# B rows of the next image but one put in front of the turned v in TensorE's order

## The chip, the cores and the metric

The kernel runs on one core of one Trainium2 chip. The metric is the device time of one execution in microseconds (us), the median over several executions.

## What is computed

The input x is four images of 32 x 32 tokens with 64 channels. Each image passes a group norm, a state-space block that scans the image in four directions, an attention of its 1024 tokens over themselves, and a mixture of eight experts of which the best two count. Cut to what matters:

```python
x = x + ssm(_gn(x))            # w_in, depthwise conv, silu, 4 scans, norm, gate, w_out
t = _to_tokens(x)
t = t + _L1_attn_ref(_ln_t(t)) # softmax(v v^T) v, with v = layer norm of t
t = t + _L1_ffn_ref(_ln_t(t))  # router, top 2 of 8 experts

# in the state-space block, for every direction
x_dbl = x_flat @ w_xproj
dts, Bp, Cp = split(x_dbl)
delta = softplus(dts @ w_dt + b_dt)
h = h * exp(delta * A) + (delta * u) * Bp
y = einsum('gdn,gn->gd', h, Cp)
```

## The kernel before

The kernel works image by image, with four engines and PSUM tiles pA, pB, pC and pD of 128 partitions by 1024 columns. Every engine has a program of its own, and the order in it is written out by hand; semaphores tie the engines together. A first stage brings the fronts (projection, convolution, gates) of all four images and the state-space block of image 0. Then comes `step(b, more)`: the attention and the experts of image b, woven with the state-space block of image b + 1. The passes b = 0 and b = 1 are a hardware loop with more = True; they also prepare image b + 2. The pass b = 2 (more = False) and the attention and experts of the last image follow as straight code.

The names that the change touches, all in TensorE's program:

- `b0_rows(b, pA)` (recorded at L581, `pA<-xa,w_b`): two matmuls of 512 columns each, whose result is B of the first state, on all 128 partitions, for image b. In float32 each matmul appears as two in the trace. VectorE reads it once, in `scan_inputs` (L1108): db = delta x pA. Ahead of it stands a wait on `c_copied`: ScalarE must have copied the earlier contents of pA (`states`, L400 and L401).
- `keys(b)` (L788, `pB<-ident,v`): eight transposes of the normalised tokens v1. It waits for VectorE's `v1_ready` (L1245). From pB ScalarE makes the high parts of the keys (L449, L451) and VectorE the low parts (L1255), four each; the scores of the attention (L802, L803) wait for these low parts.
- `experts(b, hh)` (L863) and `experts_tokens(b, hh)` (L871, L875): the expert sums, and their way back to tokens, which VectorE's `finished` (L1317) reads.
- `scores(b, units)` (L802, L803), `count(b + 1, True)` (L697) and `attended` (L812): the first work of the next pass. `count` waits for VectorE's `dead` (L1104).

VectorE's order around the end of a pass is: `norm1(b + 1)` ending in v1 (L1245), `softplus_ln` (L1092), `keys` (L1255), `finished` (L1317), `softplus` (L1099 to L1104), `scan_inputs` (db, L1108), the inputs of the scans, and, in the next pass, the scans. ScalarE's is: `layer_norm`, `experts` (L486), `keys` (L449, L451), then the weights (L458) of the next pass. In the first stage ScalarE's order is `front(3)` (L356, L360), `keys(0)`, a table load, then the weights. VectorE's there is `keys(0)`, then `scan_inputs(1, pA)`.

Of the kernel before, what the change touches and what calls it, by code (L numbers as in the profile page):

```python
# [33 lines left out]
def hybrid_block(nc, x, w_in, conv_w, conv_b, w_xproj, w_dt, b_dt, A_log, D_param, ln_w, ln_b, w_out,  # L34
# [4 lines left out]
    with ExitStack() as ctx:  # L39
# [3 lines left out]
        def pb(name, shape):  # L43
            return ctx.enter_context(nc.psum_tensor(name, shape, F32))

        def sem(name):
            return ctx.enter_context(nc.semaphore(name))
# [115 lines left out]
        pA, pB, pC, pD = (pb(n, [P, L]) for n in ("pA", "pB", "pC", "pD"))  # L163
# [19 lines left out]
        s = {n: sem(n) for n in names}  # L183
# [27 lines left out]
        def of(t, b):  # L211
            return t[:, bass.ds(b, 1), :].rearrange("d o l -> d (o l)")
# [365 lines left out]
        def _(pe):  # L578
            def rows(dst, lhsT, src, start=True, stop=True):
                for hh in range(2):  # L580
                    last = pe.matmul(dst[:, half(hh)], lhsT, src[:, half(hh)], start=start, stop=stop)  # L581
                return last
# [91 lines left out]
            def front(b):  # L674
                front_pairs(b)
                front_rest(b)

            def delta_rows(b, p):
                rows(p, w_delta[:], of(xa, b)).then_inc(s["dt_made"], 1)
# [4 lines left out]
            def b0_rows(b, p):  # L684
                rows(p, w_b0[:], of(xa, b)).then_inc(s["b0_made"], 1)
# [5 lines left out]
            def count(b, beside):  # L691
                pe.wait_ge(s["dead_ready"], b + 1)
                if beside:
                    pe.wait_ge(s["keys_low"], 4 * b)
                else:
                    pe.wait_ge(s["c_copied"], b + 1)
                pe.matmul(pB[:, 0:1], mean_d[:], dead[:], start=True, stop=True).then_inc(s["dead_counted"], 1)  # L697

            def sum_rows(b):
                pe.wait_ge(s["db_ready"], b + 1)  # L700
                pe.wait_ge(s["live_read"], 2 * b + 2)
                pe.wait_ge(s["bcp_ready"], b + 1)
                for hh in range(2):
                    of_c = pe.matmul(pA[:, half(hh)], first_row[32:32 + NS, :], c16[:, half(hh)], start=True, stop=True)  # L704
                    of_s = pe.matmul(pB[:, half(hh)], rest[:], bcp[:, half(hh)], start=True, stop=True)
                of_c.then_inc(s["c0_made"], 1)
                of_s.then_inc(s["s_made"], 1)
# [32 lines left out]
            def directions(b, ks):  # L740
                for k in ks:
                    if k == 0:
                        pe.wait_ge(s["q_ready"], b + 1)
                    if k % 2 == 0:
                        pe.wait_ge(s["g_ready"], 4 * b + k + 1)
                    else:
                        pe.wait_ge(s["g_turned"], 2 * b + k // 2 + 1)
                    last = direction(k, k == 0, image_order)
                    if k == 3:
                        last.then_inc(s["dir_made"], 1)  # L750

            def direct(b):
                for hh in range(2):
                    pe.wait_ge(s["y_ready"], 2 * b + hh + 1)
                    pe.matmul(pB[:, half(hh)], center[:], yw[:, half(hh)], start=False,  # L755
                              stop=True).then_inc(s["yc_made"], 1)
# [26 lines left out]
            def keys(b):  # L783
                for j in range(J):
                    if j % (J // 2) == 0:
                        pe.wait_ge(s["v1_ready"], 2 * b + j // (J // 2) + 1)
                        pe.sem_inc(s["pe_seen"], 1)
                    last = pe.transpose(pB[:, j * P:j * P + P], v1[:, j, :], ident[:])  # L788
                    if j in (J // 2 - 1, J - 1):
                        last.then_inc(s["t1_made"], 1)  # L790

            def scores(b, units):
                for m, hh in units:
                    u = UNIT_ORDER.index((m, hh))
                    if u < 3:
                        pe.wait_ge(s["keys_low"], 4 * b + 2 + 2 * hh)
                    if u >= 2:
                        pe.wait_ge(s["probs_ready"], UNITS * b + u - 1)
                    own = keys_hl[:, m * P:m * P + P]
                    bank = pD[:, half(u % 2)]  # L800

                    pe.matmul(bank, own, keys_hl[:, half(hh)], start=True, stop=False)  # L802
                    pe.matmul(bank, own, keys_lh[:, half(hh)], start=False, stop=True).then_inc(s["sc_made"], 1)  # L803

            def attended(b, first, end):
                for m in range(first, end):
                    if m == 0:
                        pe.wait_ge(s["x_done"], b + 1)
                    pe.wait_ge(s["probs_ready"], UNITS * b + UNIT_ORDER.index((m, 1)) + 1)
                    pe.sem_inc(s["pe_seen"], 1)  # L810
                    for hh in range(2):
                        last = pe.matmul(pC[hh * C:hh * C + C, 0:HALF], v1[:, m, 0:C], probs[:, m, half(hh)],  # L812
                                         start=m == 0, stop=m == J - 1)
                    if m == J - 1:
                        last.then_inc(s["att_made"], 1)

            def attended_tokens(b):
                pe.wait_ge(s["oT_ready"], b + 1)
                pe.sem_inc(s["pe_seen"], 1)
                for i in range(J // 2):  # L820
                    last = pe.transpose(pC[:, HALF + i * P:HALF + i * P + P], oT[:, i * P:i * P + P], ident[:])
                last.then_inc(s["o_made"], 1)
# [34 lines left out]
            def experts(b, hh):  # L857
                pe.wait_ge(s["xgT_ready"], J * b + (hh + 1) * J // 2)
                pe.sem_inc(s["pe_seen"], 1)
                for t in range(E // 2):  # L860
                    for k in range(2):
                        first = hh * J // 2 + k * 2
                        last = pe.matmul(pC[k * C:k * C + C, hh * HALF:hh * HALF + 2 * P], expert[:, t, :],  # L863
                                         xgT[:, t, first * P:(first + 2) * P], start=t == 0, stop=t == E // 2 - 1)
                last.then_inc(s["sum_made"], 1)
# [50 lines left out]
            projected(0)  # L916
            projected_tokens(0)
            front(B - 1)
            keys(0)
            pe.wait_ge(s["c_copied"], 2)  # L920
            b0_rows(1, pA)
            pe.wait_ge(s["front_read"], 4 * B)

            def step(b, more):
                scores(b, UNIT_ORDER[0:4])
                for m in range(J):
                    if m == 0:
                        count(b + 1, True)
                    if m == 2:
                        sum_rows(b + 1)  # L930
                    if m + 2 < J:
                        attended(b, m, m + 1)
                        scores(b, UNIT_ORDER[2 * m + 4:2 * m + 6])
                attended(b, J - 2, J)
                directions(b + 1, (0,))
                attended_tokens(b)
                directions(b + 1, (1,))
                if more:
                    pe.wait_ge(s["g_ready"], 4 * b + 8)
                    pe.sem_inc(s["pe_seen"], 1)  # L940
                    delta_rows(b + 2, pA)
                directions(b + 1, (2, 3))
                live_rows(b + 1, more)
                router_rows(b)
                logits(b)
                direct(b + 1)
                if more:
                    pe.wait_ge(s["pos_ready"], b + 3)
                variance(b + 1)
                gate_columns(b)  # L950
                turned(b, 0)
                turned(b, 1)
                if more:
                    next_bc_rows(b + 2)
                turned(b, 2)
                turned(b, 3)
                projected(b + 1)
                turned(b, 4)
                turned(b, 5)
                projected_tokens(b + 1)  # L960
                turned(b, 6)
                turned(b, 7)
                experts(b, 0)
                experts(b, 1)
                keys(b + 1)
                experts_tokens(b, 0)
                experts_tokens(b, 1)
                if more:
                    pe.wait_ge(s["c_copied"], b + 3)
                    b0_rows(b + 2, pA)  # L970

            with pe.Fori(0, B - 2) as b:
                step(b, True)
# [420 lines left out]
```

## Time and profile before

| | |
|---|---|
| median of 3 executions | 304.03 us (301.82 to 308.09) |
| profiled execution | 304.85 us, of which the span is 303.1 us |
| TensorE busy | 274.2 us (90%) |
| VectorE busy | 227.8 us (75%) |
| ScalarE busy | 190.2 us (63%) |
| GpSimd busy | 16.6 us (5%) |
| chain that ended last, by engine | TensorE 56%, VectorE 22%, ScalarE 11%, issue 9% |

The first stage ends, and the first pass begins, at about 88 us of the span; the second pass begins at about 147 us, the third at about 204 us and the last image's attention at about 257 us. Times in the rows below are microseconds from the start of the span. PE is TensorE, DVE is VectorE and ACT is ScalarE. What stands in square brackets at the end of a row is how long the engine was idle just before, and what released it.

### The profile page before, as it was taken

The page shows a single profiled execution, that of the slowest core. Times are in us where ns is not written, and L with a number is a line of the kernel's source. Part 1 is how long each engine was busy: PE and PEld are TensorE (multiplying, and loading weights), DVE is VectorE, ACT ScalarE, POOL GpSimd, SP SyncE. Part 2 cuts the span into 40 slices and gives each one's busy share as a digit, 9 for nine tenths or more (in the row PEclk, how much of TensorE's full clock was granted, in tenths as well). Part 3 has the DMA queues.
Part 4 walks back from the last instruction along what each step waited for, and adds up shares of the span by engine and source line. Part 5 has one row for each costly group of instructions (what it writes and reads, how often), then busy time and mean ns, then how long its engine had stood idle before and what let it go on. Part 6 is the DMA issues. An engine that isn't in the chain of part 4 may idle for free.

```text
span 303.1 us, 3843 instructions
## 1 busy us (share of the span) xinstructions
PE 274.2 (90%) x1151; PEld 125.6 (41%) x1151; DVE 227.8 (75%) x507; ACT 190.2 (63%) x336; POOL 16.6 (5%) x22
## 2 busy tenths in 40 slices
PE   6999989988979999988999998989998869898896
PEld 5544324333433234555322454643234446223563
DVE  2543999963759998789999988899999978106561
ACT  3527996966686494986548669748583645661161
POOL 8000110000300000003000000300000000000000
PEclk9599987999997999999999989999999999999899
DMA  3300000000000000000000000000000000000000
GB/s 90 95 0 2 1 0 0 1 2 0 1 0 0 2 0 1 0 3 0 36 0 0 0 0 0 0 0 37 0 0 3 0 0 0 36 0 2 2 0 35
DMA packets 3530, 2.65 MB, mean 9 GB/s; under 512 B 2229, under 2 KB 2617, under 8 KB 3514
## 3 DMA queue, kind: packets, MB, share of 16 engines
q1 hardware_dynamic: 3514, 2.45, 2.8%
q8 instruction: 8, 0.13, 0.2%
q14 instruction: 8, 0.07, 0.1%
HBM read 1.40 MB, written 1.05 MB: 8 GB/s over the span
## 4 chain that ended last, share of the span: by engine, by line
PE 56%; DVE 22%; ACT 11%; issue 9%; DVEq 1%; ACTq 0%; POOL 0%; POOLq 0%
PE pC L812 7%; PE pC L649 6%; PE pB L736 4%; PE pD L802 4%; PE pC L660 3%; PE pD L803 3%; PE pB L772 3%; PE pA L581 2%; PE pD L847 2%; DVE xpad L1307 2%; PE pA L704 2%; PE pB L755 2%; PE pC L837 2%; ACT db L372 2%; DVE ln_p L1230 2%
## 5 line engine op out<-in xcount | busy, mean ns | idle before, releaser
L458 ACT ACTIVATE probs<-pD 128x512 f32<-128x512 f32 x64 | 37.6, 594 | 30.3 <-PE pD L803 30.0
L812 PE MATMUL pC<-probs,v 128*64 128x512 f32 x128 | 35.3, 629 | 0.7 <-issue 0.5
L802 PE MATMUL pD<-keys_hl 128*128 128x512 f16 x64 | 25.0, 390 | 3.2 <-ACT probs L458 2.6
L803 PE MATMUL pD<-keys_lh,keys_hl 128*128 128x512 f16 x64 | 24.8, 387 | 0.0
L649 PE MATMUL pC<-xpad,wconv_pair 128*128 128x512 f32 x48 | 23.1, 633 | 0.2 <-issue 0.2
L847 PE MATMUL pD<-ident,xpad 128*128 128x128 f32 x128 | 18.1, 279 | 2.1 <-DVE xpad L1307 1.3
L1307 DVE TENSOR_TENSOR xpad<-xpad,gate 128x512 f32<-128x512 f32 x32 | 19.9, 684 | 0.1
L802 PEld LDWEIGHTS pD<-keys_hl 128*128 128x128 f16 x64 | 6.2, 97 | 31.6 <-ACT probs L458 20.6
L302 POOL TENSOR_TENSOR bcp_t<-hs 16x1024 f32<-16x1024 f32 x4 | 9.4, 2358 | 178.8 <-DVE x L1199 112.0
L481 ACT ACTIVATE probs<-pD 128x512 f32<-128x512 f32 x32 | 17.5, 595 | 2.0 <-PE pD L847 2.0
L847 PEld LDWEIGHTS pD<-ident,xpad 128*128 128x128 f32 x128 | 13.7, 141 | 8.8 <-issue 7.8
L736 PE MATMUL pB<-hs,center 128*128 128x512 f32 x32 | 15.3, 602 | 0.0
L649 PEld LDWEIGHTS pC<-xpad,wconv_pair 128*128 128x128 f32 x48 | 9.6, 207 | 12.9 <-issue 11.7
L863 PE MATMUL pC<-probs,expert 128*64 128x256 f32 x128 | 14.7, 382 | 0.0
L812 PEld LDWEIGHTS pC<-probs,v 128*64 128x64 f32 x128 | 6.6, 137 | 15.9 <-issue 15.9
L458 ACT ACTIVATION_READ_ACCUMULATOR probs<-pD 128x1 f32 x64 | 12.7, 198 | 0.0
L772 PE MATMUL pB<-q,wout 128*64 128x256 f32 x32 | 8.2, 640 | 4.3 <-DVE q L1194 4.3
L660 PE MATMUL pC<-xpad,wconv_last 64*128 64x512 f32 x48 | 11.7, 610 | 0.0
L1261 DVE TENSOR_REDUCE o_d<-o_s 128x8 f32<-128x16 f32 x4 | 0.7, 165 | 14.4 <-ACT probs L458 14.4
L863 PEld LDWEIGHTS pC<-probs,expert 128*64 128x64 f32 x128 | 8.8, 137 | 4.7 <-issue 0.7
L442 ACT ACTIVATE ln_l<-ln_v 128x8 f32<-128x8 f32 x8 | 1.7, 209 | 13.8 <-DVE ln_v L1236 13.8
L704 PE MATMUL pA<-hs,first_row 16*128 16x512 f32 x16 | 9.0, 687 | 1.3 <-issue 1.3
(240 smaller groups left out, 578.9 us busy)
## 6 DMA issues: line engine op xcount, KB each, us to landing
x_tok<-in_x_dram SPq DMA_DIRECT2D x4, 256.0 KB, 2.9
out_dram<-x SPq DMA_DIRECT2D x3, 256.0 KB, 2.0
out_dram<-x SPq DMA_DIRECT2D x2, 128.0 KB, 1.7
w_in<-in_L_conv_w_in_dram SPq DMA_DIRECT2D x2, 64.0 KB
expert<-in_L_ffn_expert_w_dram SPq DMA_DIRECT2D x2, 64.0 KB
bias_blk<-in_L_ffn_expert_b_dram SPq DMA_DIRECT2D x8, 2.0 KB
wout<-in_L_conv_w_out_dram SPq DMA_DIRECT2D x1, 32.0 KB
wxp<-in_L_conv_w_xproj_dram SPq DMA_DIRECT2D x1, 18.0 KB
```

The source lines that it names most:

```text
L458: act.activation(probs[:, m, half(hh)], pD[:, half(u % 2)], ACT.Exp, scale=KEY_SCALE ** -2, accum_out=o_s[:, m, hh:hh + 1]).then_inc(s["pr ...
L481: act.activation(xgT[:, :, j * P:j * P + P], pD[:, half(j % 2)].rearrange("d (t p) -> d t p", p=P), ACT.Copy).then_inc(s["xgT_ready"], 1)
L649: pe.matmul(pC[:, half(hh)], wconv_pair[:, dy, :], image_rows(slice(0, P), b, hh, dy, 0), start=dy == 0, stop=False)
L660: last = pe.matmul(pC[:, half(hh)], wconv_last[part[hh], dy, :], image_rows(part[hh], b, hh, dy, 2 - hh), start=False, stop=dy == 2)
L736: last = pe.matmul(pB[:, half(hh)], center[:], views[k][:, hh * H // 2:(hh + 1) * H // 2, :], start=first, stop=False)
L772: last = pe.matmul(dst[:, :, ps], wout[:], slots[:, hh * J // 2:(hh + 1) * J // 2, ps], start=True, stop=True)
L802: pe.matmul(bank, own, keys_hl[:, half(hh)], start=True, stop=False)
L803: pe.matmul(bank, own, keys_lh[:, half(hh)], start=False, stop=True).then_inc(s["sc_made"], 1)
L812: last = pe.matmul(pC[hh * C:hh * C + C, 0:HALF], v1[:, m, 0:C], probs[:, m, half(hh)], start=m == 0, stop=m == J - 1)
L847: last = pe.transpose(pD[:, j % 2 * HALF + t * P:j % 2 * HALF + t * P + P], xg[j % (J // 2)][:, t * P:t * P + P], ident[:])
L863: last = pe.matmul(pC[k * C:k * C + C, hh * HALF:hh * HALF + 2 * P], expert[:, t, :], xgT[:, t, first * P:(first + 2) * P], start=t == 0, ...
L1307: dve.tensor_tensor(xg[j % len(xg)].rearrange("p (e c) -> p e c", e=E), n3[:, j:j + 1, :].to_broadcast([P, E, C]), gate[:, j, :].unsqueeze ...
```

## The change

In all three executed places `b0_rows` is issued before the turned v instead of after it: once in the first stage (image 1), and once in each of the two looped passes (images 2 and 3). In the passes it moves past `keys(b + 1)` and both `experts_tokens`; the wait on `c_copied` goes with it.

```diff
             front(B - 1)
-            keys(0)
             pe.wait_ge(s["c_copied"], 2)
             b0_rows(1, pA)
+            keys(0)
             pe.wait_ge(s["front_read"], 4 * B)
...
                 experts(b, 0)
                 experts(b, 1)
+                if more:
+                    pe.wait_ge(s["c_copied"], b + 3)
+                    b0_rows(b + 2, pA)
                 keys(b + 1)
                 experts_tokens(b, 0)
                 experts_tokens(b, 1)
-                if more:
-                    pe.wait_ge(s["c_copied"], b + 3)
-                    b0_rows(b + 2, pA)
```

On TensorE, at the end of the first stage (the difference of the two programs; the tile w_b here is the weight tile w_b0):

```order
 L660 MATMUL pC<-xpad,wconv_last 128x512 x6
 L671 MATMUL pD<-xpad,w_in 128x512 x2
+L581 MATMUL pA<-xa,w_b 128x512 x2
 L788 MATMUL pB<-ident,v 128x128 x8
-L581 MATMUL pA<-xa,w_b 128x512 x2
 L972 UNCONDITIONAL_BRANCH
 L972 ISA
```

The two matmuls of `b0_rows` now stand between the last front and the eight transposes of v, and the loop begins right behind the transposes.

On TensorE, at the end of a looped pass, the place where the rows stand now:

```order
 L847 MATMUL pD<-ident,xpad 128x128 x4
 L863 MATMUL pC<-probs,expert 64x256 x16
+L581 MATMUL pA<-xa,w_b 128x512 x2
 L788 MATMUL pB<-ident,v 128x128 x8
 L871 MATMUL pC<-bias_blk,gateT 128x256
```

They have come between the expert sums and the transposes of v. And the place that they left, at the end of the same pass:

```order
 L871 MATMUL pC<-bias_blk,gateT 128x256
 L875 MATMUL pC<-ident,xpad 128x128 x2
-L581 MATMUL pA<-xa,w_b 128x512 x2
 L972 REGISTER_ALU
 L972 COMPARE_AND_BRANCH
```

The pass now ends with the expert sums' way back to tokens, and the loop's branch follows. The programs of the other engines are unchanged.

## Rows read from the trace of the kernel before

**Rows 1.** Chain of waits, pieces in order of time (start, us, what):

```profile
85.40 0.67 ACT zs L360 x2
86.25 0.59 ACT keys_hl L449
...
145.27 1.72 PE pA L581 x4
...
199.24 1.15 DVE sp_ln L1092
```

**Rows 2.** Timeline of TensorE, end of the first stage (start, us, engine, line):

```profile
84.89 1.09 PE L788 MATMUL pB<-ident,v 128*128 128x128 f32 x8
85.82 1.88 PE L581 MATMUL pA<-xa,w_b 128*128 128x512 f32 x4
88.33 0.39 PE L802 MATMUL pD<-keys_hl 128*128 128x512 f16 x1 [0.63 <-DVE keys_hl L1255]
...
90.74 0.53 PE L802 MATMUL pD<-keys_hl 128*128 128x512 f16 x1 [1.37 <-ACT probs L458]
91.06 0.63 PE L803 MATMUL pD<-keys_lh,keys_hl 128*128 128x512 f16 x1
...
92.69 1.84 PE L812 MATMUL pC<-probs,v 128*64 128x512 f32 x4
```

**Rows 3.** Timelines of ScalarE and VectorE, end of the first stage:

```profile
76.45 1.01 ACT L401 ACTIVATE hs<-pA 16x1024 f32<-16x1024 f32 x1
...
89.99 0.60 ACT L458 ACTIVATE probs<-pD 128x512 f32<-128x512 f32 x1
...
89.75 1.22 DVE L1108 TENSOR_TENSOR db<-delta,pA 128x1024 f32<-128x1024 f32 x1
```

**Rows 4.** Timeline of TensorE, end of the first pass; the last row, of the second:

```profile
141.51 1.23 PE L788 MATMUL pB<-ident,v 128*128 128x128 f32 x8 [1.05 <-DVE v L1245]
...
145.11 1.88 PE L581 MATMUL pA<-xa,w_b 128*128 x4
146.83 0.38 PE L802 MATMUL pD<-keys_hl 128*128 128x512 f16 x1
...
149.22 0.28 PE L697 MATMUL pB<-dead,mean_d 128*128 128x1 f32 x2
149.68 1.08 PE L812 MATMUL pC<-probs,v 128*64 128x512 f32 x4 [0.17 <-ACT probs L458]
...
198.79 1.23 PE L788 MATMUL pB<-ident,v 128*128 128x128 f32 x8 [1.06 <-DVE v L1245]
```

**Rows 5.** Timelines of ScalarE (first row) and VectorE, end of the first pass:

```profile
142.17 0.59 ACT L449 ACTIVATE keys_hl<-pB 64x512 f16<-64x512 f32 x1 [1.28 <-PE pB L788]
...
141.88 1.22 DVE L1092 SCALAR_TENSOR_TENSOR sp_ln<-sp_ln,sp_a 128x1024 f32<-128x1024 f32 x1
143.22 0.68 DVE L1255 SCALAR_TENSOR_TENSOR keys_lh<-pB,keys_hl 64x512 f16<-64x512 f32 x1
...
148.28 0.15 DVE L1104 TENSOR_SCALAR dead<-marg 128x1 f32<-128x1 f32 x1
148.52 1.22 DVE L1108 TENSOR_TENSOR db<-delta,pA 128x1024 f32<-128x1024 f32 x1
```

**Rows 6.** Timelines of TensorE and VectorE, end of the third pass:

```profile
253.86 1.23 PE L788 MATMUL pB<-ident,v 128*128 128x128 f32 x8 [0.35 <-DVE v L1245]
...
255.15 0.68 DVE L1255 SCALAR_TENSOR_TENSOR keys_lh<-pB,keys_hl 64x512 f16<-64x512 f32 x1 [0.83 <-ACT keys_hl L449]
```

**Rows 7.** Busy time by stretches: length, busy PE, PEld, DVE, ACT, POOL, clock, DMA:

```profile
92.00:94.50 2.50, 2.50 (x9) 0.92 (x8) 1.89 (x6) 2.14 (x5) 0.00 (x0) 0.55 0.00 0
...
140.40:141.50 1.10, 0.06 (x2) 0.02 (x1) 1.03 (x4) 0.39 (x1) 0.00 (x0) 1.00 0.00 0
...
207.00:225.00 18.00, 17.99 (x71) 5.26 (x72) 17.82 (x15) 12.39 (x30) 0.00 (x0) 1.00 0.00 1
```

**Rows 8.** Timeline of VectorE in the second pass, at the gates:

```profile
182.61 0.17 DVE L1289 TENSOR_SCALAR gm<-gm 128x8 f32<-128x8 f32 x1 [1.07 <-ACT gm L472]
```

## The prediction

> **What bounds the kernel now.** I read three views in turn. First the chain of waits, to see which engine ends last at the places the edit touches. Ahead of the first pass it runs through ScalarE: the gate evictions of the last front (L360), then at once the four key evictions (L449, L451) [rows 1]. At the end of the first pass it goes along TensorE, over the B rows at 145.27 into the attention of the next image [rows 1]. At the end of the second pass it leaves TensorE: from 199.24 it follows VectorE through the softplus row L1092 into the scans [rows 1]. The kernel thus has no single bound: TensorE and VectorE are nearly level, and which one counts changes from pass to pass.
>
> Then the timelines at the two places, to see who waits. In the first stage TensorE turns v at 84.89 with no idle time ahead of it, does the B rows at 85.82, and then sits idle 0.63 us for VectorE's key parts and 1.37 us for ScalarE's weights [rows 2]. So TensorE is ahead there, and work placed behind the turned v lies in time that is idle anyway. At the end of a pass it is the other way round: TensorE is idle 1.05 us before the turned v in the first pass and 1.06 us in the second, waiting for VectorE's v1 [rows 4], and the B rows behind it are followed by the scores at 146.83 without a gap.
>
> Last the busy time by stretches: VectorE is busy 17.82 of the 18.00 us from 207 to 225 [rows 7]. What comes late on VectorE there has no slack to vanish in.
>
> **The change, part by part.** Nothing is added or removed. In each of three executed places four matmuls (two 512-column halves, each in two parts for float32) move from behind the turned v to in front of it. Their price is the chain's 1.72 us from their start to the next work [rows 1]; the nearest other reading is the busy time of the four, 1.88 us [rows 2, 4]. I take 1.72 as the value and 1.88 as the upper end.
>
> *The wait that moves along.* The rows wait for ScalarE's evictions of the earlier contents of pA (c_copied). In the first stage the last of them ended at 76.45 + 1.01 = 77.46 us [rows 3], over 7 us before the new place. In a pass these evictions stand in ScalarE's program ahead of projected(b + 1), on whose result v1 rests, so they are over before TensorE reaches the new place. Cost: nothing. No DMA moves; the queues of SP and POOL are not passed.
>
> *First stage.* The turned v starts at 84.89 + 1.72 = 86.61 instead of 84.89. Where ScalarE was waiting for it, its first key eviction began 142.17 - 141.51 = 0.66 us after the first transpose [rows 4, 5]. So it begins at 87.27 instead of 86.25 [rows 1], 1.02 us later; 0.70 us of the move was covered by ScalarE's gate evictions. All that follows hangs on these evictions: VectorE's low parts, the table load, the first exponential (89.99) and VectorE's db (89.75) [rows 3], because it stands behind the key parts in VectorE's order. The rows had ended at 85.82 + 1.88 = 87.70 [rows 2], two microseconds before db reads them; having them earlier buys nothing. **+1.02 us** (1.18 with the upper price). I find no slack to absorb it, since both TensorE's and VectorE's first work of the pass starts from the keys. It cannot cost less than nothing or more than the full 1.88.
>
> *End of the two looped passes.* The rows now start where TensorE is idle, 1.05 us before the turned v. That v starts 1.72 - 1.05 = 0.67 us later. In the third pass, where VectorE waits for the keys, its first key part starts 255.15 - 253.86 = 1.29 us after the first transpose [rows 6]. By that row it would start at 141.51 + 0.67 + 1.29 = 143.47 instead of 143.22 [rows 5]: only 0.25 us later, because the softplus row at 141.88 kept VectorE busy until 141.88 + 1.22 = 143.10 [rows 5] and covers the rest. With 1.88 it is 0.41. Each pass thus puts **+0.25 us** on VectorE.
>
> On TensorE the pass gains instead: the scores followed the turned v after 146.83 - 141.51 - 1.72 = 3.60 us of other work, so they start at 142.18 + 3.60 = 145.78, 1.05 us earlier. But the queue behind them meets count(b + 1) at 149.22 [rows 4], which waits for dead. VectorE wrote that by 148.28 + 0.15 = 148.43 [rows 5], now at 148.68. The attention at 149.68 [rows 4] can therefore start only some 0.5 us earlier, not 1.05. And what VectorE read from the moved rows (db at 148.52) had been ready since 145.11 + 1.88 = 146.99 [rows 4, 5], so VectorE gains nothing from them. Since VectorE has almost no idle time in the third pass [rows 7], I let its 0.25 count in both passes and TensorE's 0.5 in none.
>
> *What the clock says.* In the 1.05 us gap of the pass the granted clock is 1.00, the 2.4 GHz level, and it stays there [rows 7]; after the idle 0.63 and 1.37 us of the first stage it fell to 0.55 in 92.00:94.50, mostly the 1.2 GHz level [rows 2, 7]. Filling the gap of a pass is thus worth nothing by the rows. The Trainium skill, page "TensorE: Matmul & The Clock Gate", section "What's actually happening", has it that the low level is the default and the array's own activity releases it; by that rule too the change would gain nothing in the passes here, and it speaks against the first stage, where the scores now come after a longer gap.
>
> *Sum.* 1.02 + 0.25 + 0.25 = 1.52 us; with the upper price 1.18 + 0.41 + 0.41 = 2.00. I take 1.6, near the value of the chain. The profiled execution took 304.85 us (span 303.1 and 1.75 around it), so 306.45; against the median of the three runs, 304.03, it is 305.6. I forecast 306.0, between the two.
>
> **The rivals.**
>
> *Not slower: the passes hand TensorE's gain on.* The scores come 1.05 us earlier in both passes and all of it reaches the end, with the first stage paid: 1.02 - 2.10 = -1.08, or 303.8. For it: the chain of the first pass runs along TensorE at 145.27 [rows 1], and in the second pass VectorE does wait 1.07 us for ScalarE's gate exponential (182.61) [rows 8], so TensorE's side is not always hidden. Against: the wait of count for dead, and VectorE's 17.82 of 18.00 us in the third pass. It decides from the point where VectorE, after its scans, waits for TensorE in the second and third pass.
>
> *A longer slow stretch of TensorE in the first stage.* The idle time before the first scores grows from 0.63 to about 0.63 + 1.02 = 1.65 us, as the rows that filled it are gone. If this brings one more slow stretch on the path, it costs what such a stretch costs in the rows: the first weighted sum took 1.84 us at 92.69 against 1.08 at 149.68 [rows 2, 4], 0.76 more, and a score matmul 0.63 at 91.06 against 0.39 at 88.33 [rows 2], 0.24 more for each of four; together 1.72. That gives 306.45 + 1.72 = 308.2. For it: the fall is there already and the gap grows. Against: the stretch fell slow before too, and with the attention 1.02 us later it may as well have less work in it.
>
> *Hardly anything reaches the end.* The first stage's loss is hidden when ScalarE comes later to the keys for another reason, or a TensorE wait elsewhere takes it up: then only the passes' 0.5 remains, 305.3. For it: 0.70 us is already covered by the gate evictions. Against: these evictions began as soon as the convolution allowed, and nothing in the edit moves them.
>
> **How the numbers follow.** I give the forecast 0.52, no slower 0.17, the longer slow stretch 0.17 and hardly anything 0.14. The likeliest is 306.0, its own range 305.5 to 306.9 (1.5 us on the median, 2.0 on the profiled execution). The three runs of before lie between 301.82 and 308.09, so the whole range must take in the rivals and something of that scatter: 303.0 to 308.5. About one in ten lies below, when TensorE's gain passes on and the runs fall low, and one in ten above, when the slow stretch is longer. Two per cent, about what a measurement of this kernel can tell from no change, is 6.1 us: below 298.0 or above 310.1. No case gives the first, 0.03; the slow stretch twice over could give the second, 0.06; so 0.91 within.
>
> **What would show it.** In the first stage: the B rows at about 84.9 without a wait, the first key eviction about 1.0 us later after the last gate eviction (an idle ScalarE in front of L449, where there was none), and TensorE idle about 1.6 us before the first scores. At the end of a pass: no gap before the B rows, the turned v about 0.7 us later, VectorE's first key part with a small wait for ScalarE of about 0.2 us, scores straight behind the expert sums, and an idle TensorE before count. If VectorE shows waits for TensorE in the third pass, the passes count otherwise than I say; if ScalarE has no idle time before the first key eviction, the first stage does.

## The result and the profile after

The changed kernel is slower, by less than one per cent: a ratio of 1.0086 to the kernel before, 95% interval 1.0047 to 1.0124. On the median of before that the forecast used, 304.03 us, this is 306.6 us (305.5 to 307.8), inside the forecast range and near the 306.0 forecast. The ratio leaves out every execution more than 1.5% above the fastest of its kernel, which is 16 of 26 for the changed kernel but 5 of 25 for the one before and takes most of the change's added time at a low clock out of the ratio, so the comparisons below take all executions (but for three disturbed ones of before, far above the rest, and one of an experiment) and set them against their clock. With all of them counted, the median is 309.3 us against 304.6, outside the range. The profiled execution took 309.5 us, with a span of 307.8 and a mean granted clock of 0.949; the one of before had a span of 303.1 at 0.959.

First, TensorE's timeline at the end of the first stage, after the change (start, us, engine, line; in brackets the idle time before and its end), which answers to [rows 2]:

```profile
82.37 1.98 PE L581 MATMUL pA<-xa,w_b 128*128 128x512 f32 x4
84.19 1.04 PE L788 MATMUL pB<-ident,v 128*128 128x128 f32 x8
86.91 0.39 PE L802 MATMUL pD<-keys_hl 128*128 128x512 f16 x1 [1.69 <-DVE keys_hl L1255]
...
89.32 0.61 PE L802 MATMUL pD<-keys_hl 128*128 128x512 f16 x1 [1.37 <-ACT probs L458]
...
91.35 1.97 PE L812 MATMUL pC<-probs,v 128*64 128x512 f32 x4
...
95.07 1.34 PE L812 MATMUL pC<-probs,v 128*64 128x512 f32 x4
```

The timelines of ScalarE and VectorE there, after the change, which answer to [rows 1] (its key eviction) and [rows 3]:

```profile
84.82 0.59 ACT L449 ACTIVATE keys_hl<-pB 64x512 f16<-64x512 f32 x1 [0.98 <-PE pB L788]
...
88.57 0.60 ACT L458 ACTIVATE probs<-pD 128x512 f32<-128x512 f32 x1
...
88.33 1.22 DVE L1108 TENSOR_TENSOR db<-delta,pA 128x1024 f32<-128x1024 f32 x1
```

The B rows run without a wait, ScalarE is idle 0.98 us before the first key eviction where it had no idle time, and TensorE's gap before the first scores has grown from 0.63 to 1.69 us. The first exponential comes 88.57 - 82.37 = 6.20 us after TensorE's first work behind the last front; before, it was 89.99 - 84.89 = 5.10. That is 1.10 us. But the second weighted sum (95.07) is now slow as well as the first (91.35). By the busy time in stretches, after the change (length, busy PE, PEld, DVE, ACT, POOL, then clock), the clock is at its low level much longer than in [rows 7]:

```profile
86.90:89.30 2.40, 1.04 (x4) 0.31 (x4) 2.34 (x3) 2.37 (x5) 0.00 (x0) 0.90 0.00 0
89.30:95.00 5.70, 5.68 (x14) 1.78 (x14) 4.98 (x8) 3.62 (x9) 0.00 (x0) 0.50 0.00 0
...
209.00:225.00 16.00, 15.99 (x62) 4.46 (x61) 15.86 (x14) 10.52 (x27) 0.00 (x0) 1.00 0.01 1
...
234.00:245.00 11.00, 10.30 (x36) 6.11 (x34) 7.85 (x26) 4.17 (x9) 0.00 (x0) 0.69 0.01 2
```

Then the end of the first pass. TensorE's timeline after the change, the last row being the count in the third pass; it answers to [rows 4]:

```profile
141.66 1.98 PE L581 MATMUL pA<-xa,w_b 128*128 x4
143.48 1.04 PE L788 MATMUL pB<-ident,v 128*128 128x128 f32 x8
...
146.88 0.38 PE L802 MATMUL pD<-keys_hl 128*128 128x512 f16 x1
...
150.08 0.38 PE L697 MATMUL pB<-dead,mean_d 128*128 128x1 f32 x2 [0.64 <-DVE dead L1104]
150.39 1.08 PE L812 MATMUL pC<-probs,v 128*64 128x512 f32 x4
...
207.02 0.38 PE L697 MATMUL pB<-dead,mean_d 128*128 128x1 f32 x2 [0.56 <-DVE dead L1104]
```

VectorE's timeline there, after the change, the last row being the end of the second pass; it answers to [rows 5]:

```profile
143.14 1.22 DVE L1092 SCALAR_TENSOR_TENSOR sp_ln<-sp_ln,sp_a 128x1024 f32<-128x1024 f32 x1
144.74 0.68 DVE L1255 SCALAR_TENSOR_TENSOR keys_lh<-pB,keys_hl 64x512 f16<-64x512 f32 x1 [0.38 <-ACT keys_hl L449]
...
149.80 0.15 DVE L1104 TENSOR_SCALAR dead<-marg 128x1 f32<-128x1 f32 x1
150.04 1.22 DVE L1108 TENSOR_TENSOR db<-delta,pA 128x1024 f32<-128x1024 f32 x1
...
201.75 0.68 DVE L1255 SCALAR_TENSOR_TENSOR keys_lh<-pB,keys_hl 64x512 f16<-64x512 f32 x1 [0.37 <-ACT keys_hl L449]
```

TensorE no longer waits before the turned v, but VectorE now waits 0.38 and 0.37 us for its first key part, and the count waits 0.64 and 0.56 us for VectorE. From the softplus row L1092 to db it is 150.04 - 143.14 = 6.90 us; before, 148.52 - 141.88 = 6.64. In the second pass, by the same two rows, it is 206.88 - 200.16 = 6.72 against 205.63 - 199.16 = 6.47. So the first pass has put 0.26 us on VectorE and the second 0.25. From L1092 to the first weighted sum it is 7.25 us against 7.80, so TensorE is 0.55 us nearer to VectorE.

Last, TensorE's timeline at the gates of the third pass, first before, then after:

```profile
233.69 1.95 PE L837 MATMUL pC<-router,xpad 64*128 64x8 f32 x16 [0.24 <-ACT xpad L468]
235.57 1.98 PE L755 MATMUL pB<-q,center 128*128 128x512 f32 x4
```

The chain of waits after the change has the same two as its pieces (start, us, what):

```profile
234.96 3.04 PE pC L837 x16
238.00 3.72 PE pB L755 x4
```

Nothing in the program differs here, yet the two take 2.8 us longer, because the clock is low. This need not come from the change: another execution of the unchanged kernel (e0 below) has the two slow as well, in TensorE's timeline:

```profile
230.75 2.60 PE L837 MATMUL pC<-router,xpad 64*128 64x8 f32 x16 [0.24 <-ACT xpad L468]
233.28 3.78 PE L755 MATMUL pB<-q,center 128*128 128x512 f32 x4
```

The turned v of the third pass comes at 258.51 in this execution and at 253.86 in that of before [rows 6], 4.65 us later, whereas VectorE's work after the scans was 1.24 us later (L1264 at 228.30 and 227.06). These differences cannot be read as shares of the two causes. TensorE's first work behind the last front started 2.52 us earlier in the changed kernel's execution (82.37 against 84.89), before the change can act: its clock was 1.00 from 40 to 52 us, where the one of before had 0.72.

Such single pairs say little, so here is how all executions compare. Each has a span and a mean granted clock c. Stretches that do not mix the two levels show the clock at 1.00 (2.4 GHz) or 0.50 (1.2 GHz), so 2 (1 - c) times the span is the time at 1.2 GHz. For the kernel before this time varies from 13.9 to 35.0 us between executions of one and the same program. Over all kernels run here each microsecond of it goes with 0.31 us more of span (0.017 either way); a common slope with an offset for each kernel leaves a scatter of 0.7 us. The medians show it without a fit: executions with 16.5 to 18.6 us at 1.2 GHz, before 301.2 (24 executions) and after 302.4 (2); with 23.5 to 25.5, 303.5 (20) and 305.5 (7); with 30.5 to 32.5, 306.3 (7) and 307.7 (8). The loss thus has two parts: **2.07 us (0.32 either way) at the same clock, and 6.2 us (2.3 either way) more at 1.2 GHz in the mean, 29.0 against 22.8, which is 6.2 x 0.31 = 1.9 us.** The means of all executions, 308.7 and 304.7 us, differ by the sum of the two. The split leans on the common slope. With a slope of its own (0.36, 0.04 either way, against 0.33, 0.03 either way, before), the changed kernel would lie only 1.6 us above the kernel before where both have 17 us at 1.2 GHz, so the split is good to about half a microsecond.

### The profile page after: what moved, and what is told of

Read it like the earlier page. It is cut to its first block, busy times and chain, and to the rows that moved or that the text cites. A ratio compares the mean times of both kernels' runs of the same rounds, so it can differ in the third digit from the quotient of the medians.

```text
span 307.8 us, 3843 instructions
## 1 busy us (share of the span) xinstructions
PE 277.7 (90%) x1151; PEld 127.7 (41%) x1151; DVE 227.8 (74%) x507; ACT 190.6 (62%) x336; POOL 16.5 (5%) x22
## 4 chain that ended last, share of the span: by engine, by line
PE 53%; DVE 24%; ACT 10%; issue 8%; SPq 2%; DMA 1%; DVEq 0%; ACTq 0%
PE pC L812 7%; PE pB L736 4%; PE pD L802 4%; PE pB L755 4%; PE pA L581 4%; PE pC L649 4%; PE pC L863 4%; PE pD L847 3%; PE pD L803 3%; PE pC L837 3%; PE pB L772 3%; DVE xpad L1307 2%; PE pC L660 2%; ACT db L372 2%; PE pA L881 2%
## 5 line engine op out<-in xcount | busy, mean ns | idle before, releaser
L802 PE MATMUL pD<-keys_hl 128*128 128x512 f16 x64 | 25.5, 399 | 4.3 <-ACT probs L458 2.6
L649 PE MATMUL pC<-xpad,wconv_pair 128*128 128x512 f32 x48 | 21.9, 606 | 0.2 <-issue 0.2
L847 PE MATMUL pD<-ident,xpad 128*128 128x128 f32 x128 | 18.6, 284 | 2.3 <-DVE xpad L1307 1.1
L755 PE MATMUL pB<-q,center 128*128 128x512 f32 x16 | 11.9, 884 | 0.0
L423 ACT ACTIVATE q<-pB 128x512 f32<-128x512 f32 x8 | 4.8, 602 | 10.4 <-PE pB L755 10.4
L1255 DVE SCALAR_TENSOR_TENSOR keys_lh<-pB,keys_hl 64x512 f16<-64x512 f32 x8 | 5.5, 683 | 7.2 <-ACT keys_hl L449 7.1
```

Of the source, the lines that this page charges most:

```text
L649: pe.matmul(pC[:, half(hh)], wconv_pair[:, dy, :], image_rows(slice(0, P), b, hh, dy, 0), start=dy == 0, stop=False)
L847: last = pe.transpose(pD[:, j % 2 * HALF + t * P:j % 2 * HALF + t * P + P], xg[j % (J // 2)][:, t * P:t * P + P], ident[:])
```

## The experiments

In the table, the offset is the difference of span from before at the same clock, with the 95% interval; the next column is the mean time at 1.2 GHz in an execution (before: 22.8, 1.2 either way). The order theory says that the delay of the keys is what costs, the clock theory that TensorE's longer gaps bring more time at 1.2 GHz. Only the ratios of the changed kernel and of e8 leave 1 out.

| kernel | median us | ratio (interval) | offset us | us at 1.2 GHz |
|---|---|---|---|---|
| changed kernel | 309.3 | 1.0086 (1.0047 to 1.0124) | +2.07 (0.32) | 29.0 (2.0) |
| e0 before again | 304.1 | 0.9983 (0.9938 to 1.0028) | +0.10 (0.43) | 21.6 (2.5) |
| e1 first stage only | 307.0 | 1.0030 (0.9967 to 1.0093) | +1.41 (0.43) | 26.1 (3.2) |
| e2 passes only | 307.0 | 1.0004 (0.9957 to 1.0051) | +0.14 (0.44) | 27.6 (3.7) |
| e3 half in front, passes | 305.3 | 1.0006 (0.9962 to 1.0051) | -0.19 (0.45) | 24.9 (3.7) |
| e4 changed, first stage filled | 305.3 | 1.0030 (0.9983 to 1.0077) | +1.61 (0.43) | 20.6 (4.0) |
| e5 passes only, filled | 305.0 | 1.0017 (0.9982 to 1.0052) | +0.62 (0.43) | 20.7 (2.6) |
| e6 half in front, first stage | 303.6 | 0.9969 (0.9928 to 1.0011) | +0.03 (0.44) | 19.0 (3.0) |
| e7 before, first stage filled | 304.9 | 1.0021 (0.9982 to 1.0059) | +0.57 (0.43) | 21.9 (2.7) |
| e8 before, third pass filled | 303.0 | 0.9929 (0.9885 to 0.9973) | +0.41 (0.45) | 16.1 (3.4) |
| e9 e6 and e8 together | 302.4 | 0.9968 (0.9926 to 1.0010) | -0.12 (0.44) | 18.3 (2.7) |

**The kernel before, for its clock.** No edit.

> The kernel before, unchanged, for the granted clock of each of its executions. Order theory (the first stage costs 1.0 us and each pass 0.35, the rest of the difference is the clock's): its executions lie on a line of span against time at the 1.2 GHz level with the slope of the changed kernel's (0.42 us for each us at 1.2 GHz: 302.4 us at 18.1 and 309.4 at 34.7), but about 1.7 to 2.2 us below it at the same clock. Clock theory (the change costs nothing but slow stretches): both kernels' executions lie on one line, and the kernel before merely spends less time at 1.2 GHz.

The expectation of the order theory held for the most part: the changed kernel lies 2 us above it at the same clock. But it also spends 6 us more at 1.2 GHz, so both theories have a share.

**The two places apart.** e1 has only the first hunk of the change, e2 only the second.

> The B rows in front of the turned v in the first stage alone; the passes as before. Order theory: ScalarE idle about 1.0 us before the first key eviction, and the span 1.0 us longer than before at the same clock. Clock theory: 2 to 3 us longer, with more slow stretches ahead of the first weighted sums, as the gap before the first scores grows from 0.63 to about 1.7 us. Rival that hardly anything reaches the end: within 0.4 us of before.

> The B rows in front of the turned v in the two looped passes alone; the first stage as before. Order theory: VectorE waits about 0.37 us for ScalarE before its first key part in both passes, and the span grows by 0.4 to 0.8 us at the same clock, although the weighted sums start 0.5 us earlier. Rival that TensorE's gain passes on: 1 to 2 us faster than before. Clock theory: same as before.

The timelines of ScalarE and of TensorE in e1 repeat those of the changed kernel:

```profile
84.87 0.59 ACT L449 ACTIVATE keys_hl<-pB 64x512 f16<-64x512 f32 x1 [0.97 <-PE pB L788]
...
86.96 0.39 PE L802 MATMUL pD<-keys_hl 128*128 128x512 f16 x1 [1.69 <-DVE keys_hl L1255]
```

The first stage carries most of the offset, 1.41 us with 1.0 expected inside its interval. For the passes the expected 0.4 to 0.8 is met only at the edge: 0.14 (0.44 either way) alone, and 0.66 (0.48) as the difference of the changed kernel and e1. That they made the kernel 1 to 2 us faster is excluded. For the clock theory the two are no clear case: e1, which has the long gap, spends 3.3 us (3.4 either way) more at 1.2 GHz than the kernel before, and e2, whose first stage is that of before, unexpectedly 4.8 us (3.9 either way) more.

**Half of the rows in the gap.** In the passes of the kernel before:

```diff
+                if more:
+                    pe.wait_ge(s["c_copied"], b + 3)
+                    b0_half(b + 2, pA, 0)
                 keys(b + 1)
                 experts_tokens(b, 0)
                 experts_tokens(b, 1)
                 if more:
-                    pe.wait_ge(s["c_copied"], b + 3)
-                    b0_rows(b + 2, pA)
+                    b0_half(b + 2, pA, 1).then_inc(s["b0_made"], 1)
```

> In the passes only one of the two B matmuls (0.86 us, less than the gap of 1.05 us) stands in front of the turned v, the other behind the tokens as before; the first stage as before. The turned v is then not delayed. Order theory: VectorE's wait before the first key part is gone, and the time is that of before within 0.3 us, since TensorE's gain of about 0.5 us ends in the wait of the count for VectorE. Rival that TensorE's gain passes on: 0.5 to 1.7 us faster than before.

VectorE's and TensorE's timelines in e3, at the end of the first pass (its lines lie some lower than in the kernel before):

```profile
143.25 0.68 DVE L1260 SCALAR_TENSOR_TENSOR keys_lh<-pB,keys_hl 64x512 f16<-64x512 f32 x1
...
148.54 1.22 DVE L1113 TENSOR_TENSOR db<-delta,pA 128x1024 f32<-128x1024 f32 x1
...
148.90 1.08 PE L815 MATMUL pC<-probs,v 128*64 128x512 f32 x4
```

VectorE's wait is gone, db comes when it came before, and the weighted sum is 0.8 us earlier (148.90 against 149.68) in each of two passes. The offset is -0.19 (0.45 either way), where 1.6 us would have been due. TensorE's gain in the passes does not reach the end.

**Filling the first stage's gap.** In the changed kernel, two matmuls on operands at hand, into a free tile, their result unused:

```diff
             keys(0)
             pe.wait_ge(s["front_read"], 4 * B)
+            fill(1, pC, 2)
```

> The changed kernel, with 1.72 us of dense matmuls (results unused) between the turned v and the first scores, where TensorE has come to be idle 1.69 us. Clock theory (the longer gap before the first scores brings the added time at 1.2 GHz): the mean time at 1.2 GHz falls from 29.0 us to about 22 to 25, the first weighted sums run at 2.4 GHz, and the time falls by 1.5 to 2.3 us; at the same clock it stays 2.0 us over before. Rival that the added slow stretches come from elsewhere (the passes, or chance): mean time at 1.2 GHz stays at about 29 and the time that of the changed kernel.

TensorE's timeline in e4 (the fill is L690, its lines are a few lower) and the stretch of it (busy time and clock):

```profile
84.86 1.88 PE L690 MATMUL pC<-xa,w_b 128*128 128x512 f32 x4
86.71 0.39 PE L807 MATMUL pD<-keys_hl 128*128 128x512 f16 x1
...
90.59 1.08 PE L817 MATMUL pC<-probs,v 128*64 128x512 f32 x4 [0.17 <-ACT probs L458]
...
82.00:90.00 8.00, 6.63 (x26) 2.88 (x25) 4.60 (x6) 6.80 (x14) 0.00 (x0) 1.00 0.00 0
90.00:97.00 7.00, 6.83 (x32) 2.22 (x30) 6.93 (x9) 4.60 (x13) 0.00 (x0) 1.00 0.01 2
```

With the gap filled the clock stays at 1.00, the weighted sum takes 1.08 us, and over all executions the time at 1.2 GHz falls by 8.4 us (4.4 either way). The median goes from 309.3 to 305.3 us. The offset at the same clock stays, 1.61 against 2.07, a difference within its interval of 0.50. This parts the two causes: useless work in the gap takes the clock's share away and leaves that of the order. It was run in another series than the changed kernel, but the kernel before spent 22.1, 22.6 and 23.4 us at 1.2 GHz in the three series, so nothing points to the series. And as e4 lacks the added slow time, its 1.61 us is the better measure of what the order costs.

The same stretch of the first stage in the profiles of the changed kernel, e1, the kernel before and e4, in this order:

```profile
86.00:97.00 11.00, 8.72 (x25) 2.69 (x26) 10.12 (x13) 7.56 (x18) 0.00 (x0) 0.69 0.00 0
86.00:97.00 11.00, 8.67 (x25) 2.69 (x26) 10.12 (x13) 7.60 (x17) 0.00 (x0) 0.69 0.00 0
86.00:97.00 11.00, 9.00 (x29) 2.85 (x29) 9.33 (x13) 8.84 (x19) 0.00 (x0) 0.84 0.00 0
86.00:97.00 11.00, 9.46 (x40) 2.84 (x38) 10.80 (x13) 8.42 (x20) 0.00 (x0) 1.00 0.01 1
```

Both profiles with the long gap have 0.69, which is 2 x 0.31 x 11 = 6.8 us at 1.2 GHz. With the first stage of before, three profiles (before, e0, e3) have 0.84, which is 3.5 us, and three (e2, e5, e8) have 1.00. So in the profiles the long gap goes with 3.3 to 6.8 us more at 1.2 GHz, a size that fits the 6.2 of the mean; but these are two profiles, and e2 has added time without the long gap.

**Filling the old place in the passes.** e2 with 1.72 us of unused matmuls where the B rows had stood (fill(b + 2, pD, 2) behind the tokens).

> The B rows in front of the turned v in the passes alone, with as many dense matmuls (1.72 us, results unused) left at the old place ahead of the scores. The scores then come about 0.7 us later than before instead of 1 us earlier. Order theory: VectorE still waits about 0.37 us for the keys in both passes, TensorE's gain is gone; at the same clock 0.7 to 1.4 us slower than before, as the weighted sums start 0.7 us later. Rival that neither place in the passes is on the path: within 0.3 us of the kernel with the passes alone changed, at the same clock. Clock theory: time at 1.2 GHz back at 22 us from 27.6.

VectorE's and TensorE's timelines in e5, at the end of the first pass:

```profile
140.79 0.68 DVE L1262 SCALAR_TENSOR_TENSOR keys_lh<-pB,keys_hl 64x512 f16<-64x512 f32 x1 [0.38 <-ACT keys_hl L449]
...
147.51 1.08 PE L817 MATMUL pC<-probs,v 128*64 128x512 f32 x4 [0.18 <-ACT probs L458]
```

VectorE waits as in e2, and TensorE has lost its gain. The offset, 0.62, is 0.48 over that of e2 (0.58 either way): a size the runs cannot tell from nothing. The time at 1.2 GHz is 6.9 us below that of e2 (4.5 either way), as the clock theory said. Which gap of e2 brings its added time is not shown, as the one profile of e2 does not hold it.

**Half of the rows in the first stage.** As in e3, but in the first stage: one matmul ahead of keys(0), the other behind.

> In the first stage only one of the two B matmuls (0.86 us) in front of the turned v, the other behind it; the passes as before. Order theory: 0.70 us is covered by ScalarE's gate evictions, so the first key eviction comes 0.16 us late and the time at the same clock is 0.1 to 0.4 us over before. Rival that the cost goes with the work moved: half of 1.43, 0.7 us.

ScalarE's and TensorE's timelines in e6:

```profile
84.44 0.59 ACT L449 ACTIVATE keys_hl<-pB 64x512 f16<-64x512 f32 x1
...
86.53 0.39 PE L805 MATMUL pD<-keys_hl 128*128 128x512 f16 x1 [0.83 <-DVE keys_hl L1259]
```

ScalarE has no idle time left before its key eviction. Half of the work costs 0.03 us (0.44 either way), the whole 1.41: the cost does not go with the work moved (half of it would be 0.7 us), which fits a cost that begins where ScalarE's gate evictions no longer cover the delay. The clock theory is not borne out here: TensorE's gap before the scores is 0.83 us, longer than the 0.63 of before, yet e6 spends 3.8 us (3.2 either way) less at 1.2 GHz than the kernel before. With some ten such comparisons, differences that just clear their interval, as this one and e2's do, can be chance.

**Filling the gaps of the kernel before.** In the first stage (e7, 0.43 us before the first scores, 1.29 us behind the first two), or in the third pass (e8: 0.86 us ahead of the router's tokens, 1.5 us ahead of the projection); e9 is e6 with the fills of e8. `keep_clock` (L881) is in the kernel before, which fills two gaps of the last image with it; its matmuls' results are unused.

```diff
+                if not more:
+                    keep_clock(4)
                 router_rows(b)
...
                 turned(b, 3)
+                if not more:
+                    keep_clock(7)
                 projected(b + 1)
```

> The kernel before, with dense matmuls (results unused) in TensorE's two gaps of the first stage: 0.43 us in the gap of 0.63 us ahead of the first scores, 1.29 us in the gap of 1.37 us behind the first two scores; the scores of the first four units are written out ahead of the loop for that, in the same order. Clock theory: one slow stretch less at the start of the first attention, the mean time at 1.2 GHz some 3 us lower than before and the time 1 us shorter, so faster than both kernels. Rival that slow stretches fall by chance: no change against before.

> The kernel before, with dense matmuls (results unused) in two gaps of TensorE in the third pass, a stretch that the change leaves alone: 0.86 us in the gap of 0.99 us ahead of the turned tokens of the router, and 1.5 us in the gap of 2.39 us ahead of the projection. Clock theory (time is lost where TensorE's gaps bring the 1.2 GHz level, wherever they are): the mean time at 1.2 GHz falls from 22.4 us by 3 to 7 us, and the time by 1 to 2.3 us. Rival that slow stretches fall by chance or that VectorE's chain hides them there: no change.

> One of the two B matmuls in front of the turned v in the first stage, the other behind it, and the two gaps of the third pass filled. Order theory: no cost over the kernel with the third pass alone filled at the same clock (within 0.4 us). Clock theory: the fastest of all kernels run, 1 to 3 us under the kernel before. Rival: no difference from before.

TensorE's timeline in e8 at the third pass (the fills are L881), and the stretch of e7's first stage:

```profile
227.48 1.03 PE L881 MATMUL pA<-keys_hl 128*128 128x512 f16 x4
228.66 1.03 PE L829 MATMUL pD<-ident,xpad 128*64 128x128 f32 x8 [0.15 <-DVE xpad L1249]
...
231.82 3.06 PE L755 MATMUL pB<-q,center 128*128 128x512 f32 x4
...
240.66 1.67 PE L881 MATMUL pA<-keys_hl 128*128 128x512 f16 x7
```

```profile
84.00:97.00 13.00, 12.39 (x51) 4.74 (x50) 12.42 (x14) 9.48 (x22) 0.00 (x0) 1.00 0.00 1
```

e7 missed: its first stage ran at 1.00 in the profile, but over all executions the time at 1.2 GHz is that of before (0.9 us lower, 2.9 either way), and at the same clock it is 0.57 us slower; why is not settled. e8 met its expectation: 6.7 us (3.6 either way) less at 1.2 GHz, though L755 at 3.06 us is still slow in the profiled execution, and a ratio of 0.9929, the only one here clear below 1. It beats both kernels. e9 lies 0.53 us (0.57 either way) below e8 at the same clock, so half of the rows in front show no cost here either, as the order theory asked. It spends 4.5 us (2.9 either way) less at 1.2 GHz than before, but its ratio does not leave 1 out, so that it is the fastest of all is not shown.

## Why the prediction was right, and where it was not

*First stage.* Right in mechanism and nearly in size. The forecast had the first key eviction 1.02 us later behind an idle ScalarE and a gap of about 1.65 us before the scores; the profile shows 0.98 idle and 1.69, and e1 puts 1.41 us (0.43 either way) on the end. The term of the sum was 1.02 and lies at the lower edge of that interval. That 0.70 us of the move is covered by the gate evictions agrees with e6, where moving 0.86 us costs 0.03 (0.44 either way). The rival by which hardly anything reaches the end falls with e1.

*Passes.* The forecast had the turned v 0.67 us later, VectorE waiting about 0.2 and ending up 0.25 us later, the count waiting for dead, and the weighted sum 0.5 us earlier. The profile shows a wait of 0.38, VectorE 0.26 later, a count that waits 0.64 and 0.56 us, and a weighted sum 0.55 us earlier. That VectorE's share reaches the end is not shown: e2 alone has 0.14 (0.44 either way), the changed kernel less e1 0.66 (0.48 either way). That TensorE's gain counts for nothing is shown by e3. So the rival that is not slower is out.

*The sum.* 1.52 to 2.00 us, taken as 1.6, against 2.07 (0.32 either way) at the same clock, and 1.61 (0.43 either way) in e4, where the first stage's clock did not fall. But that 306.0 came so near to 306.6 is partly luck: the sum holds nothing for the clock, and the ratio holds little of it. Over all executions the mean rose by 4.0 us, and the median, 309.3, lies outside the range.

*The clock.* This step failed: the forecast let the clock count for nothing, and had the longer slow stretch of the first stage only as a rival, with a chance of 0.17. In its place the runs showed 6.2 us (2.3 either way) more at 1.2 GHz, worth 1.9 us, about as much as the delay itself. The rival's price, 1.72 us for one more slow stretch, was near that, and its 308.2 lies nearer to the mean of all executions, 308.7, than the forecast does. That the first stage's gap brings the added time is supported by e4, where filling the gap takes it away, and by the profiles, 0.69 with the gap against 0.84 and 1.00 without it. It is not shown to be all of it: e1 alone is not clear of nothing, and e2 has 4.8 us more with the gap as before. For the passes the sentence that filling TensorE's gap is worth nothing held in so far as nothing was gained: e2 has more time at 1.2 GHz, and e5, with dense work at the old place, does not. Where that time of e2 falls stays open.

By the Trainium skill, page "TensorE: Matmul & The Clock Gate", section "What's actually happening", which the prediction cited against the first stage, the low level is the default and the array's activity releases it. The profile of the changed kernel agrees: after 1.69 and 1.37 us of idle time TensorE ran at 0.50 from 89.30 to 95.00. The same place is not slow in every execution: in e2, e5 and e8, after 0.62 and 1.37 us of idle time, the clock stayed at 1.00 from 86 to 97.

## What to carry to other kernels

Before work is moved into an engine's gap, look at what it leaves behind: here the rows filled a gap that was free, and without them there TensorE's clock was lower, 0.69 against 0.84 and 1.00. Compare the length of the moved work with the slack of the engine that reads the next result: 0.86 us in front cost nothing that could be measured, 1.72 us cost 1.4. And compare executions at the same granted clock, since the kernel before alone went from 301.2 to 306.3 us of span between 17 and 31 us at 1.2 GHz; dense, useless matmuls in a gap can tell the clock's share from that of the order, though e7's fill left the mean clock as it was.

## What was not expected of the hardware

The time at 1.2 GHz varied from 13.9 to 35.0 us between executions of the unchanged program, and each microsecond of it went with 0.31 us of span. Filling one gap of 1.69 us with useless work moved the median of the changed kernel from 309.3 to 305.3 us. Filling two gaps of the third pass of the kernel before took 6.7 us (3.6 either way) off its time at 1.2 GHz, and gave the only ratio clear below 1, while filling those of its first stage took nothing off.
